# Moving the query selection, the copy X2T and the MH masks within the step of a fused attention and experts kernel

## What was changed

In TensorE's list the two selections of queries stand behind score chunk 8 instead of 10, the down projection behind score chunk 10, the turning of X2 ahead of score chunk 12, and the gate logits behind max chunk 14. In ScalarE's list the copies of queries come behind exponentials 8 and 9 instead of 10 and 11, and the copy X2T ahead of exponential 12. In VectorE's list maximum 14 is taken at the end of the step ahead of the logits' maximum instead of at the start of the next, and the MH masks stand directly behind the gates' scaling. No instruction is added or removed.

```diff
@@ TensorE
                 score_chunk(i0, 8)
-                score_chunk(i0, 9)
-                max_chunk(i1, 10)
-                score_chunk(i0, 10)
                 queries(i2, 0)
                 queries(i2, 1)
+                max_chunk(i1, 10)
+                score_chunk(i0, 9)
+                score_chunk(i0, 10)
+                down(m2)
                 max_chunk(i1, 11)
                 score_chunk(i0, 11)
+                x2_turn(m1)
                 score_chunk(i0, 12)
-                down(m2)
                 max_chunk(i1, 12)
-                x2_turn(m1)
                 max_chunk(i1, 13)
                 score_chunk(i0, 13)
+                max_chunk(i1, 14)
                 logits(m1)
-                max_chunk(i1, 14)
@@ ScalarE
                 exps(i0, 8)
+                queries(i2, 0)
                 exps(i0, 9)
+                queries(i2, 1)
                 exps(i0, 10)
-                queries(i2, 0)
                 exps(i0, 11)
-                queries(i2, 1)
+                turned_x2(m1)
                 exps(i0, 12)
-                turned_x2(m1)
                 exps(i0, 13)
@@ VectorE
                 logits_less(m2)
-                maxima(i0, 14)
                 logits_number(m2)
...
                 gates_scale(m2)
+                hidden_masks(m2)
                 maxima(i1, 0)
...
                 maxima(i1, 9)
-                hidden_masks(m2)
                 hidden_mask(m2)
...
                 maxima(i1, 13)
+                maxima(i1, 14)
                 logits_max(m1)
```

## What the kernel has to compute

```python
x = hidden_states                                   # (16, 256, 128)
q, k, v = (proj(layernorm(x), W, b) for W, b in ((Wq, bq), (Wk, bk), (Wv, bv)))
dist = clip(arange(L)[None, :] - arange(L)[:, None], -64, 8) + 64
attn = softmax(q @ k.T * scale + einsum('bhld,lrd->bhlr', q, dist_emb[dist]) * scale)
x = x + (attn @ v).reshape(B, L, H) @ Wo.T + bo
y = layernorm(x)
logits = y @ gate_w.T
sel, rw = argmax(logits), sigmoid(max(logits))
for e in range(8):
    xs = y * (rw * (sel == e))[:, None]
    out = out + (xs @ w_up[e].T) * silu(xs @ w_gate[e].T) @ w_down[e].T
x = x + out
```

## Where the time went without the edit

| | |
|---|---|
| median of 3 runs | 518.26 us (516.48 to 518.88) |
| the profiled execution | 516.16 us, span 514.2 us |
| granted TensorE clock, mean of the span | 0.983 |
| TensorE matmul busy | 458.2 us (89%) |
| VectorE busy | 395.5 us (77%) |
| ScalarE busy | 280.7 us (55%) |
| GpSimd busy | 150.1 us (29%) |
| chain that ended last, by engine | PE 42%, DMA 22%, ACT 15%, SPq 7%, DVE 5% |

### One profiled run, no edit

One profiled execution on the slowest core, in us unless ns is written; L12 is line 12 of the kernel. 1 busy time (PEld: TensorE's weight loads), 2 busy tenths in 40 slices (PEclk: granted clock), 3 DMA queues, 4 the chain that ended last, 5 costly groups with the idle time before them and its releaser, 6 DMA issues.

```text
span 514.2 us, 19464 instructions
## 1 busy us (share of the span) xinstructions
PE 458.2 (89%) x8190; PEld 378.4 (74%) x8190; DVE 395.5 (77%) x1036; ACT 280.7 (55%) x530; POOL 150.1 (29%) x248
## 2 busy tenths in 40 slices
PE   4587887899999999999999999999999899988877
PEld 1355676678796979697979788887979697867544
DVE  6536557688988888888888898889888888884653
ACT  1314474748383938475665757584839385527010
POOL 3402112333332424141414242333324240213200
PEclk8779999999999999999999999999999999999999
DMA  6164443352626171807162534526261708000000
GB/s 182 55 140 124 84 134 76 111 98 95 126 94 126 50 170 38 182 4 200 21 171 49 144 75 126 94 97 125 93 125 60 151 6 201 7 24 11 2 11 10
DMA packets 47414, 47.50 MB, mean 92 GB/s; under 512 B 7648, under 2 KB 36704, under 8 KB 47328
## 3 DMA queue, kind: packets, MB, share of 16 engines
q1 hardware_dynamic: 44256, 42.07, 33.1%
q10 hardware_dynamic: 3072, 4.20, 3.8%
HBM read 23.05 MB, written 18.87 MB: 82 GB/s over the span
## 4 chain that ended last, share of the span: by engine, by line
PE 42%; DMA 22%; ACT 15%; SPq 7%; DVE 5%; issue 4%; ACTq 2%; POOL 2%; DVEq 0%; POOLq 0%
DMA Z<-M 11%; PE SC L388 8%; DMA turned_q<-QP 8%; ACT QP L732 8%; PE MX L388 7%; PE SC L395 6%; PE MX L395 5%; PE MX L370 4%; ACT PT L697 4%; DMA Z<-QD 4%; SPq L326 4%; SPq L335 3%; ACTq L749 2%; ACT QD L735 2%; PE PO L470 1%
## 5 line engine op out<-in xcount | busy, mean ns | idle before, releaser
L1037 DVE TRANSPOSE_TENSOR_REDUCE MXR<-MX 128x16 f32<-128x512 f32 x256 | 176.0, 707 | 40.6 <-PE MX L395 38.5
L697 ACT ACTIVATE PT<-SC 128x512 f32<-128x512 f32 x256 | 146.3, 599 | 61.7 <-PE SC L395 55.6
L388 PE MATMUL MX<-Z,K 128*128 128x128 f16 x832 | 80.4, 219 | 11.3 <-issue 6.0
L388 PE MATMUL SC<-Z,K 128*128 128x128 f16 x832 | 80.4, 219 | 7.5 <-DMA Z<-M 4.2
L395 PE MATMUL SC<-R,TZ 128*128 128x64 f16 x1408 | 70.3, 192 | 0.0
L395 PE MATMUL MX<-R,TZ 128*128 128x64 f16 x1408 | 70.2, 192 | 0.0
L388 PEld LDWEIGHTS MX<-Z,K 128*128 128x128 f16 x832 | 53.4, 97 | 16.6 <-issue 7.2
L470 PE MATMUL PO<-PT,VS 128*32 128x256 f32 x1024 | 61.9, 382 | 2.5 <-DVE OT L987 2.2
L395 PEld LDWEIGHTS SC<-R,TZ 128*128 128x128 f16 x1408 | 58.2, 97 | 0.0
L395 PEld LDWEIGHTS MX<-R,TZ 128*128 128x128 f16 x1408 | 58.2, 97 | 0.0
L388 PEld LDWEIGHTS SC<-Z,K 128*128 128x128 f16 x832 | 49.6, 97 | 11.2 <-DMA Z<-M 6.4
(11 more groups left out here) (133 smaller groups left out, 999.7 us busy)
## 6 DMA issues: line engine op xcount, KB each, us to landing
turned_q<-QP SPq DMA_DIRECT2D x32, 512.0 KB, 3.3
R<-turned_q SPq DMA_DIRECT2D x64, 256.0 KB, 4.9
Z<-QD ACTq DMA_DIRECT2D x64, 64.0 KB, 4.6
XF<-in_x SPq DMA_DIRECT2D x16, 128.0 KB, 4.9
XB<-in_x SPq DMA_DIRECT2D x16, 128.0 KB, 4.7
out<-Y SPq DMA_DIRECT2D x16, 128.0 KB, 3.8
Z<-M SPq DMA_DIRECT2D x64, 2.0 KB, 5.5
WF<-in_w_all SPq DMA_DIRECT2D x1, 768.0 KB, 4.5
```

The source lines that it names most:

```text
L388: last = mm(bank[:, P * g:P * g + P], keys_of, Z[bt.par][:, :, g, QR * lb:QR * lb + QR], start=g == 0, stop=g == NG - 1 and not groups, sk ...
L697: copy(PT[bt.par][:, rt, :, QR * lb:QR * lb + QR], SC[n % 2][:, :].rearrange("p (h l) -> p h l", h=NH), ACT.Exp, scale=SCALE).then_inc(s_e ...
L1037: v.tensor_reduce(MXR[:, rt, :].rearrange("p (j g b) -> p g j b", j=4, b=8)[:, :, :, lb], MX[n % 2][:, :].rearrange("p (h l) -> p h l", l= ...
```

## Measured

Change in run time: +1.0%.

The changed kernel takes 522.99 us (median of 4 runs, 522.28 to 524.03) against 518.1 us before (median of 4 runs): a ratio of 1.010, 95% interval 1.0069 to 1.0131. It is slower, outside the predicted range of 504 to 518 us and on the other side of no change. The profiled execution has a span of 520.5 us and a mean granted clock of 0.98. That of the kernel before (516.16 us) lies about 2 us under its median, so differences of a step between the two traces overstate the medians a little.

A forecast was written before the change was run, and what follows sets the result against it. TensorE, running its program in order, was taken as the bound (47.76 of 50 us busy). Savings of 0.4 and 0.3 us made 0.7 us a step, in about 12 of 16 steps: 8 us, rounded to 7, giving 511 us, range 504 to 518.

The forecast's parts named there:

- the masks (0.83 us) fill 0.61 us of VectorE's idle time before maximum 0: On VectorE before maximum 0: the moved masks fit idle time, and HM ends 0.8 us earlier, so the down projection needs no wait.
- logits' term: On TensorE, gate logits waiting 0.76 us a step for X2T: the earlier copy saves about 0.4 us a step.
- transfers' term: Queries' copies land about 1 us earlier, so the turned copy, R and Z<-M do too: 0.3 us a step.
- third term: The masks on VectorE, moved before maximum 0: 0.83 us put into 0.61 us of idle time, with no cost in the sum.
- The other side: ScalarE's two 1.8 us copies between exponentials 8 and 10 make chunks 11 to 13 wait: 523 us; slower given 0.10.

## Review

### Why the prediction was wrong

The prediction said 511 us, range 504 to 518, as the sum of three terms: 0.4 us a step from the logits, 0.3 us a step from the maxima's transfer, and the MH masks (four VectorE comparisons that mark each token's pair of experts) for nothing. Measured were 522.99 us against 518.1 us before.

**The main cause is the MH masks in front of maximum 0.** TensorE's max chunk 2 needs the bank that VectorE's maximum 0 frees, and waited 1.21 us for it in every step. With the masks alone put back behind maximum 9 the kernel took 510.16 us in place of 522.99 us, and with the masks alone moved in the kernel before it took 522.58 us in place of 518.14 us.

The step that failed is "the masks (0.83 us) fill 0.61 us of VectorE's idle time before maximum 0". Even as it stands, 0.83 us is 0.22 us more than 0.61 us, and the sum put nothing for it. The 0.61 us was also read in one step; in twelve steady steps of that kernel the idle time was 0.18 to 1.23 us. Beyond that the step was wrong in two ways, of about the same size:

- *The idle time was not room that would stay.* In the kernel before VectorE was idle there because max chunk 0 was late: TensorE waited 0.33 us for the transfer Z<-QD in front of it. In the same step score chunk 0 waited 0.37 us for Z<-M, which made max chunk 2 late for another reason: it started 1.18 us after maximum 0, where 0.78 us is enough. The prediction counted on the change to bring such transfers forward, and so it took the room away. With the transfers on time and the masks back behind maximum 9, maximum 0 starts 0.53 us after the gates' scaling starts (425 ns of work), with 0.10 us of VectorE's idle time left before it, and max chunk 2 follows 0.78 us after that. Masks of 0.86 us in between start maximum 0 0.59 us later (they fill the 0.10 us and overlap their neighbours at both ends), and max chunk 2 comes the whole 1.90 - 1.31 = 0.59 us later. With GpSimd's neighbouring cuts (the splitting of OC16 and XN into f16 halves) made narrow, the kernel took 515.98 us with the masks in front of maximum 0 and 509.35 us with them behind maximum 9: 6.6 us for the place alone.
- *The duration was read beside another neighbour.* The four masks took 0.83 us behind maximum 9 and 1.50 us behind the gates' scaling, where GpSimd cuts OC16 and XN. With those cuts made narrow the masks took 0.86 us in the same place, and the kernel 7.0 us less.

The rest, from four traces, one step each, split at the gates' scaling (GUF), at max chunk 2 and at the turning of the maxima (L594, `max_turn`):

| us | GUF to chunk 2 | chunk 2 to L594 | L594 to the next GUF | step |
|---|---|---|---|---|
| before | 2.21 | 16.86 | 8.38 | 27.45 |
| changed | 2.53 | 17.06 | 8.37 | 27.96 |
| changed, masks back | 1.31 | 17.03 | 8.38 | 26.72 |
| changed, masks in place, narrow cuts | 1.90 | 17.03 | 8.38 | 27.31 |

In the kernel before the first stretch differs from step to step, 1.5 to 3.0 us with a mean of 2.15 us over twelve steps; in the other three it repeats within 0.04 us.

- *The logits' term of 0.4 us a step was wrong too.* The stretch that holds the queries, the logits and X2T did not get shorter; it got 0.2 us longer, although the wait for X2T is gone. In the following a delay is counted between the starts of two pieces, beyond what they are apart where nothing holds the second; so counted, the wait for X2T (0.76 us in the list of waits) was 0.92 us. The selection of queries now starts 0.28 us late, since GpSimd has not finished QK. Score chunk 12 starts 0.45 us late behind the turning of X2 (0.29 us with the masks back), because exponential 10 comes behind both copies of queries. The number of the expert is ready later, behind maximum 14, and `experts` starts 0.40 us late behind the selection of keys in place of 0.17. Two small ones are new as well, 0.13 us at max chunk 3 and 0.06 us ahead of the logits. So 0.92 + 0.17 = 1.09 us of delays gave way to 0.28 + 0.45 + 0.40 + 0.13 + 0.06 = 1.32 us. The prediction saw the first two of these, but let one hide the other and gave them 0.4 us together, where 0.73 us was measured; it missed the rest.
- *The transfers' term of 0.3 us was too small.* With the masks back max chunk 2 starts 2.21 - 1.31 = 0.90 us sooner than in this step of the kernel before, and 2.15 - 1.31 = 0.84 us sooner than in its mean. The copies of queries come earlier, so R (the queries read back) and the maxima's row of Z do too, as the queue of SyncE shows, with L594 (TensorE) for reference:

Before:

```profile
264.35 0.33 PE L594 MATMUL BA<-I,MXC 128*128 128x128 f32 x1
264.56 2.45 ACTq L749 DMA_DIRECT2D Z<-QD  x4
264.64 1.86 SPq L326 DMA_DIRECT2D R<-turned_q  x4
265.04 0.18 DVE L1166 TENSOR_SCALAR M<-MN 128x32 f16<-128x32 f32 x1
266.59 2.60 SPq L335 DMA_DIRECT2D Z<-M  x4
```

Changed:

```profile
267.12 1.75 SPq L326 DMA_DIRECT2D R<-turned_q  x4
268.04 0.33 PE L594 MATMUL BA<-I,MXC 128*128 128x128 f32 x1
268.25 2.47 ACTq L749 DMA_DIRECT2D Z<-QD  x4
268.73 0.18 DVE L1166 TENSOR_SCALAR M<-MN 128x32 f16<-128x32 f32 x1
268.97 2.70 SPq L335 DMA_DIRECT2D Z<-M  x4
```

R is issued 0.92 us ahead of L594 instead of 0.29 us behind it, and Z<-M 0.93 us behind it instead of 2.24 us: the row of maxima was ready at 265.22 before and stood behind R in the queue until 266.59. Z<-QD is issued at the same point in both (0.21 us behind L594), and its wait went all the same. That R, issued 1.2 us earlier, leaves it the DMA engines sooner fits this, but no run tried it by itself, so the cause of that part stays open.

The two terms that missed cancelled by luck: 0.7 us a step was forecast for the change without the masks, and 27.40 - 26.73 = 0.67 us was measured, with 510.16 us against the 511 us of the text. The sum came out from wrong parts, and only the third term, the masks, decided the outcome.

*The other side* named in the prediction, that ScalarE's copies of queries make chunks 11 to 13 wait over 1 us a step and give 523 us, hit the time and not the cause. In the changed kernel the list of waits has 0.27 us a step of the score chunks for ScalarE, and with the masks back and the same order on ScalarE the kernel took 510.16 us.

What the masks' move was to buy was little: with the masks back the down projection starts 0.12 us late behind the score chunk ahead of it, as it waits for HM. At most this 0.12 us a step was bought with 27.96 - 26.73 = 1.23 us.

### What to carry to other kernels

Before a piece is put into an engine's idle time, ask what made the engine idle, and whether the same change takes that away: here most of the idle 0.61 us was the echo of a late transfer, and the change brought the transfers forward. Look at more than one step, too: the idle time was 0.18 to 1.23 us. A piece put in front of the instruction that frees a double-buffered bank is paid by the engine that fills the bank, by as much as that instruction comes later (0.59 us for 0.59 us here), however idle the first engine is on average (VectorE was busy 77%). And a duration read from a row holds only beside the neighbours it was read with: look at what GpSimd runs at the new place before moving a VectorE piece there.

### What the runs showed of the hardware

A VectorE mask of 128x256 f16, made by comparing a tensor with a column of scalars, took 243 to 284 ns in the changed kernel with the masks put back behind maximum 9. Beside GpSimd's cuts of OC16 and XN, in the changed kernel, it took 274 to 689 ns (shortest, median, longest of 40):

```profile
L1053 DVE TENSOR_SCALAR MH<-EID,PAIR x40: 274/396/689, 164.9 to 417.3; 128x256 f16<-128x256 f16 x40
```

The same line in the kernel with the cuts made narrow, masks in the same place:

```profile
L1053 DVE TENSOR_SCALAR MH<-EID,PAIR x40: 276/280/282, 165.4 to 411.8; 128x256 f16<-128x256 f16 x40
```

The ends of three of the four masks line up with GpSimd's. The first mask, the first two together, and the last two together, in narrow windows of the changed kernel's timeline:

```profile
276.76 0.34 DVE L1053 TENSOR_SCALAR MH<-EID,PAIR 128x256 f16<-128x256 f16 x1
```

```profile
276.76 0.71 DVE L1053 TENSOR_SCALAR MH<-EID,PAIR 128x256 f16<-128x256 f16 x2
```

```profile
277.38 0.88 DVE L1053 TENSOR_SCALAR MH<-EID,PAIR 128x256 f16<-128x256 f16 x2
```

GpSimd's three instructions beside them are the second half of the cut of OC16, which ends at 276.34 + 0.67 = 277.01, and the two halves of the cut of XN, which end at 276.98 + 0.41 = 277.39 and 277.47 + 0.71 = 278.18. The first mask ends at 277.10, the second at 277.47 and the last at 278.26, each 0.08 to 0.09 us after one of these. The third, begun ahead of the last half cut, took 274 ns. So a mask was not slowed in proportion; it ended when GpSimd's instruction was over. The Trainium skill, page "SBUF — State Buffer", section "SBUF: two separate sides", says that VectorE and GpSimd share one pair of ports, "an exclusive lock, not a bandwidth split": a VectorE instruction in a two-port mode, or one with two inputs in SBUF against a GpSimd instruction that reads SBUF, and a GpSimd instruction do not run together, and whichever starts second blocks until the first is done. For the cuts the trace agrees, with the 0.08 and 0.09 us above; whether the masks run in such a mode it does not show.

It does not agree for every instruction of GpSimd. In the kernel before, the power for RS (L1277, 128x2) ran from 282.96 to 283.74 beside the same masks, and all four of them were done at 283.57, at 248 to 284 ns each:

```profile
282.96 0.78 POOL L1277 TENSOR_TENSOR RS<-VE,HALF 128x2 f32<-128x2 f32 x1
```

GpSimd is slowed as well. This power took 0.78 us in the kernel before, beside the masks, and 1.00 us in the changed kernel, where the two-input HM products of VectorE run beside it; it took 1.00 us too with the masks alone moved, and 0.78 us again with them put back.
